# All loads of the adjacency issued by GpSimd instead of SyncE, in a 1-core graph layer kernel

## What was changed

The block of GpSimd issues the loads of the adjacency, all 55 of them, in the same order, with the same waits and semaphores as before, after it has built the identity. They so go through GpSimd's software queue, in which the descriptors are written by GpSimd. SyncE keeps the loads of u and x. The stores stay with ScalarE.

```diff
--- before.py
+++ after.py
@@ -139,23 +139,6 @@
         def _(sp):
             sp.dma_start(xd_flat[:, :], u_rows[:, :]).then_inc(u_loaded, 16)
             sp.dma_start(xc_flat[:, :], x_rows[:, :]).then_inc(x_loaded, 16)
-            for s in range(SLOTS):
-                sp.dma_start(adj_ring[:, s * SLOT:(s + 1) * SLOT], adj_tiles[s]).then_inc(adj_loaded[s], 16)
-            with sp.Fori(1, MAIN // SLOTS) as r:
-                for s in range(SLOTS):
-
-                    sp.wait_ge(tile_used, (r - 1) * SLOTS + s + 1)
-                    sp.dma_start(adj_ring[:, s * SLOT:(s + 1) * SLOT],
-                                 adj_tiles[r * SLOTS + s]).then_inc(adj_loaded[s], 16)
-
-            first = 0
-            for n, (at, width, used) in enumerate(LAST):
-
-                sp.wait_ge(tile_used, used)
-                sp.dma_start(adj_ring[:, at:at + width],
-                             adj_last[first:first + P * width].rearrange("(p c) -> p c", p=P)
-                             ).then_inc(last_loaded[n], 16)
-                first += P * width
 
         @block.gpsimd
         def _(pool):
@@ -163,6 +146,23 @@
             pool.wait_ge(ident_zero, 1)
             nc.gpsimd.affine_select(out=ident[:, :], in_=ident[:, :], compare_op=ALU.not_equal, fill=1.0,
                                     base=0, pattern=[[-1, P]], channel_multiplier=1).then_inc(ident_ready, 1)
+            for s in range(SLOTS):
+                pool.dma_start(adj_ring[:, s * SLOT:(s + 1) * SLOT], adj_tiles[s]).then_inc(adj_loaded[s], 16)
+            with pool.Fori(1, MAIN // SLOTS) as r:
+                for s in range(SLOTS):
+
+                    pool.wait_ge(tile_used, (r - 1) * SLOTS + s + 1)
+                    pool.dma_start(adj_ring[:, s * SLOT:(s + 1) * SLOT],
+                                   adj_tiles[r * SLOTS + s]).then_inc(adj_loaded[s], 16)
+
+            first = 0
+            for n, (at, width, used) in enumerate(LAST):
+
+                pool.wait_ge(tile_used, used)
+                pool.dma_start(adj_ring[:, at:at + width],
+                               adj_last[first:first + P * width].rearrange("(p c) -> p c", p=P)
+                               ).then_inc(last_loaded[n], 16)
+                first += P * width
 
         def multiply(pe, at, blocks, first, width):
 
```

## The program it belongs to

```
keep   = (u >= 0.1)                       # u: 8192 x 64, f32
x_drop = x * keep / (1.0 - 0.1)           # x: 8192 x 64, f32
y      = x + matmul(adj, x_drop)          # adj: 8192 x 8192, f32, 256 MiB
out    = (y - mean(y)) / sqrt(var(y) + 1e-5)   # over the 64 columns of each row
```

## Where the time went without the edit

| | |
|---|---|
| time, median of 3 runs | 647.86 us (647.54 to 647.97) |
| the profiled execution: its time, its span | 647.95 us, 646.2 us |
| TensorE matmul busy | 508.4 us (79%) |
| VectorE, ScalarE busy | 38.8 us, 37.7 us |
| GpSimd busy | 0.7 us |
| DMA: bytes moved, mean rate over the span | 274.89 MB, 425 GB/s |
| chain that ended last | DMA 67%, PE 32% |

### Profiler output for the unedited kernel

The page is one execution under the profiler, slowest core; times in us unless marked ns, Lnnn a source line. Parts: engine busy times, 40 slices in busy tenths (PEclk is TensorE's granted clock), DMA queues, the critical chain, the costliest instruction groups (busy, mean ns, idle before and its releaser), DMA issues.

```text
span 646.2 us, 6234 instructions
## 1 busy us (share of the span) xinstructions
PE 508.4 (79%) x2906; PEld 217.7 (34%) x2906; DVE 38.8 (6%) x42; ACT 37.7 (6%) x56; POOL 0.7 (0%) x6
## 2 busy tenths in 40 slices
PE   0286888787879787877978797778798879867997
PEld 0132333233334332333433343233333323222356
DVE  3920000000000000000000000000000000000000
ACT  0000020002002000200200020010002000100001
POOL 0000000000000000000000000000000000000000
PEclk9998988979989897989889798998898979888999
DMA  9999999999999999999999999999999999999995
GB/s 375 426 430 438 436 438 436 438 433 426 427 423 430 435 438 438 438 435 429 429 429 423 438 435 438 438 435 432 426 432 423 435 435 438 441 427 419 422 422 228
DMA packets 8794, 274.89 MB, mean 425 GB/s; under 512 B 1232, under 2 KB 1488, under 8 KB 2256
## 3 DMA queue, kind: packets, MB, share of 16 engines
q1 hardware_dynamic: 8208, 272.63, 98.0%
q10 hardware_dynamic: 576, 2.10, 0.8%
HBM read 272.63 MB, written 2.10 MB: 425 GB/s over the span
## 4 chain that ended last, share of the span: by engine, by line
DMA 67%; PE 32%; SPq 0%; issue 0%; ACT 0%; DVE 0%
DMA adj_ring<-adj_tiles 56%; PE acc L172 30%; DMA adj_ring<-adj_last 11%; PE acc L194 1%; PE z L180 1%; PE z L186 0%; SPq L148 0%; PE z L202 0%; SPq L141 0%; SPq L143 0%; SPq L140 0%; SPq L155 0%; ACT sq L270 0%; ACT std L273 0%; DVE y L313 0%
## 5 line engine op out<-in xcount | busy, mean ns | idle before, releaser
L172 PE MATMUL acc<-adj_ring,xd 128*64 128x384 f32 (+1 forms) x2560 | 476.5, 535 | 132.9 <-DMA adj_ring<-adj_tiles 121.2
L172 PEld LDWEIGHTS acc<-adj_ring,xd 128*64 128x64 f32 x2560 | 191.8, 147 | 411.4 <-issue 256.0
L299 DVE TENSOR_REDUCE sq_sum<-sq 128x6 f32<-128x384 f32 (+1 forms) x10 | 5.7, 566 | 570.3 <-ACT sq L260 570.3
L258 ACT COPY aggT<-acc 128x384 f32<-128x384 f32 (+1 forms) x10 | 4.9, 489 | 579.0 <-PE acc L172 579.0
L194 PE MATMUL acc<-adj_ring,xd 128*64 128x128 f32 x252 | 15.1, 276 | 1.7 <-DMA adj_ring<-adj_last 1.7
L194 PEld LDWEIGHTS acc<-adj_ring,xd 128*64 128x64 f32 x252 | 13.7, 137 | 3.4 <-DMA adj_ring<-adj_last 2.6
L258 ACT ACT_TABLE_LOAD x9 | 11.5, 1283 | 1.2 <-DVE eps L317 1.1
L263 ACT ACT_TABLE_LOAD x9 | 11.5, 1283 | 0.2
L180 PE MATMUL z<-xc,ident 128*128 (+1 forms) x20 | 9.3, 549 | 0.0
L186 PEld LDWEIGHTS z<-ident,aggT 128*128 128x128 f32 x62 | 7.7, 191 | 3.3 <-ACT aggT L258 3.2
L186 PE MATMUL z<-ident,aggT 128*128 128x128 f32 x62 | 8.7, 277 | 0.0
(11 more groups left out here) (20 smaller groups left out, 7.8 us busy)
## 6 DMA issues: line engine op xcount, KB each, us to landing
adj_ring<-adj_tiles SPq DMA_DIRECT2D x36, 6144.0 KB, 32.7
adj_ring<-adj_last SPq DMA_DIRECT2D x3, 6144.0 KB, 33.3
adj_ring<-adj_last SPq DMA_DIRECT2D x2, 4096.0 KB, 26.6
adj_ring<-adj_last SPq DMA_DIRECT2D x3, 2048.0 KB, 27.3
adj_ring<-adj_last SPq DMA_DIRECT2D x2, 1536.0 KB, 26.7
xd<-u SPq DMA_DIRECT2D x1, 2048.0 KB, 7.8
xc<-x SPq DMA_DIRECT2D x1, 2048.0 KB, 12.2
out<-xc ACTq DMA_DIRECT2D x1, 1728.0 KB, 23.2
```

The lines of the kernel that those rows point to most:

```text
L172: last = nc.tensor.matmul(acc[h * D:(h + 1) * D, 0:width], xd[:, first + b, :], adj_ring[:, col:col + width], start=(first + b == 0), stop ...
L258: nc.scalar.copy(aggT[:, 0:width], acc[:, 0:width]).then_inc(acc_copied, 1)
L299: nc.vector.tensor_reduce(sq_sum[:, 0:cb], sq[:, 0:cb], AX.X, ALU.add).then_inc(sq_summed, 1)
```

## Forecast, written ahead of the run

The prediction took the kernel to be bound by its transfers, at 431 GB/s. It added 9 us of idle DMA engines to 648 us for 657 us, 8 in 10 between 647.5 and 668.

## Measured

Run time went up by 1.3%.

The kernel takes 655.79 us (655.02 to 657.38, 4 runs) against 647.72 us (647.54 to 647.97, 4 runs) of the kernel before: a ratio of 1.013, 95% interval 1.0117 to 1.0142, or 8.1 us more. The profiled execution took 656.35 us, with a span of 654.7 us.

The account below looks back on a forecast made before the run.

Parts of the forecast that it names:

- the wait for x at the start: Start of the kernel: u and x share the engines with the adjacency, so DMA engines idle from 56 to 65 us.
- the middle would not change: Middle of the kernel: same bytes, buffers and waits; loads issued about two ahead hide slower issue, so little effect.
- queues share by whole rows: Start of the kernel: with rows of 16 KB against 48, u and x end after some 16.8 MB.
- x was put at 39 us: Start of the kernel: u and x, 4.2 MB, would end at about 39 us; before, x landed at 13.5 us.
- The first tile was put at 11.9 us: Start of the kernel, after xd is whole: PE needs 11.9 us for the first tile.
- the forecast 64: Start of the kernel: xd whole at 52 us, first slot free at 64, against 40.1 us before.
- The case against: Start: smaller pieces or late software queue land x before about 30 us; time stays 648 us; within 0.2% 0.15, faster 0.08.

## Afterwards

### Why the prediction was right

**The main cause is the wait for x at the start.** When the adjacency's loads leave SyncE's queue, u and x no longer go ahead of the first three tiles but share the DMA engines with them. x lands at 35.1 us instead of 13.4, `xd` and so the first matmul come late, the first slot of the ring is loaded again at 62.85 instead of 40.07 us, and the DMA engines, which bound the kernel, start next to nothing from 55 to 64 us (2 GB/s there, against 437 before) and stand still for 7.6 us of it. The time rose by 8.1 us. The experiments tie it down from both sides. In the table the engines stand still from the end of the last row of a load to the start of the next one, by the packet records of the traces (a packet is one piece of a transfer, with its own record; the windows count it where it starts):

| what was run | x landed, us | engines still, us | time, us |
|---|---|---|---|
| the kernel before, one hardware queue | 13.4 | none | 647.7 |
| everything on GpSimd's queue, u and x first | 14.3 | none | 648.5 |
| the change, first three tiles in rows of 16 KB | 20.8 | none | 648.5 |
| the change | 35.1 | 56.5 to 64.1 | 655.8 |
| u and x on ScalarE's, adjacency on SyncE's hardware queue | 43.3 | 57.2 to 71.6 | 662.8 |
| the change, u and x in rows of 8 KB | 53.2 | 56.3 to 81.4 | 673.8 |

Once x is later than the engines can cover, the time follows it: x 8.2 us later cost 7.0 us more, and 18.1 us later 18.0 us more. The engines stood still for 7.6, 14.4 and 25.0 us, and the time rose by 8.1, 15.2 and 26.1 us.

**That the middle would not change was right.** The prediction held that a load is issued about two loads ahead, so a slower issue is hidden. Issuing one load occupies GpSimd for 0.53 us, SyncE for 0.33 us; a 6144 KB tile landed 31.9 us after its issue, against 32.7 before, and the rate after the idle stretch is 432 GB/s, as before.

**That queues share by whole rows was right.** The prediction took the share from a store late in the kernel, during which 5.7 bytes moved for each of its own, while the row lengths, 13.5 KB against 48 KB, ask for 4.6; it then went by the row lengths, 48 KB against 16 KB. The time from u's landing to x's, times 431 GB/s, over the 2.1 MB of x, gives the bytes that moved for each byte of x: 19.5 us or 4.0 with rows of 48 KB against 16 (the same with two hardware queues), 9.8 us or 2.0 with 16 against 16, and 34.1 us or 7.0 with 48 against 8. The row lengths ask for 4, 2 and 7. The packet records show the turns themselves: each packet of a load is one whole row, 49,152 bytes of a tile and 16,384 of u or x, and between the last row of u and the last row of x 128 rows of x and 128 rows of the adjacency ended, after the change and with two hardware queues alike. The Trainium skill, "DMA: Bandwidth & Descriptors", section "Queues, rings and completion order", says that each engine takes turns between queues, a whole packet at a time; this trace agrees, 128 packets to 128. The same page of the Trainium skill, section "SWDGE vs HWDGE vs iDMA", gives packets of preferably at most 4096 B; the packets here had up to 49,152 B, and the measurement decides.

**Sizes were off, partly in opposite directions.** x was put at 39 us, which is 16.8 MB at 431 GB/s from the first microsecond on with both queues starting together, and it came at 35.1. They did not start together: by the packet records u's first row started at 1.9 us and the adjacency's at 5.9, and 1.1 of u's 2.1 MB had moved by then. Each byte of it spared three of the adjacency, about 7.5 us at 431 GB/s (an estimate). With u and x on ScalarE's queue and the adjacency on SyncE's it was the other way round: the adjacency's first row started at 1.8 us and u's 2.4 us later, and x came at 43.3 us, which is the 39 us with both added. Why the second queue waited so long was not isolated. The first tile was put at 11.9 us, as before, and took 13.9 us (48.90 to 62.8), because TensorE's first matmuls ran at half pace for 5.5 us instead of 2.8. So the slot was free at 62.8 us instead of the forecast 64, the engines stood still for 7.6 us instead of 9, and the time came out 1.2 us under the forecast of 657 us. That it came so near is partly luck: the sum had no head start in it, and the slow first tile took back 2.0 of the 3.9 us by which x came early.

**The case against did not occur.** It was that the software queue cuts its loads into smaller pieces or starts late enough for x to land before about 30 us. It did start late, its first row 4.0 us after u's, but not by enough, and its rows were taken whole. It did happen once the rows of the first three tiles were cut by hand to 16 KB: x landed at 20.8 us, and the kernel took 648.5 us.

**What stays open.** In the three slower kernels the time rose by 0.5 to 1.1 us more than the engines stood still, and 0.9 us were left in the two kernels without an idle stretch (everything on GpSimd's queue, and the first three tiles in rows of 16 KB). Where these came from was not isolated.

### What to carry to other kernels

A queue is also an order: here the small loads that the first computation needs landed first (13.4 us) while they stood in the same queue as the bulk, and not when they stood in another (35.1 and 43.3 us). If they must stand in another, look at the row lengths, since in every run here two queues were served a row each in turn, and cut the rows of the bulk that is in flight with them (648.5 us here) or hold the bulk back (not run here). To see whether such a delay costs anything, compare the time when the first buffer comes free with the time when the transfers issued ahead run out; in these runs only what lay beyond was paid, and then nearly one for one, since transfers bound the kernel.

### What the runs showed of the hardware

The software queue fed the engines as fully as the hardware queue: 433 GB/s from 100 to 600 us with every load on it, against 432 before, and about 0.9 us in 648 for the whole launch.

TensorE's first matmuls after a long wait took twice as long as the later ones. The first tile after the change in windows, its matmul line alone (us, PE and PEld with instructions, PEclk, DMA share, GB/s):

```profile
50.00:52.00 2.00, 2.00 (x8) 0.72 (x6) 1.00 0.91 393
52.00:54.00 2.00, 2.00 (x8) 0.72 (x6) 1.00 0.96 418
...
56.00:58.00 2.00, 2.00 (x16) 0.85 (x12) 1.00 0.00 0
```

8 instructions in 2 us became 16. The granted clock is listed as 1.00 (the 2.4 GHz level) all along, but that is no reading: the trace's clock records begin only at 54.4 us, where the pace doubles, and at 30.7 us in the kernel before. There the first tile and a later tile, for which a record exists, go at the same pace, 6 instructions in a microsecond:

```profile
29.00:30.00 1.00, 1.00 (x6) 0.28 (x4) 1.00 0.68 295
```

```profile
60.00:61.00 1.00, 1.00 (x6) 0.34 (x4) 0.00 (x0) 0.00 (x0) 0.00 (x0) 0.50 0.11 49
```

The second is listed as 0.50, the 1.2 GHz level, after TensorE had waited for 5.5 us; so by their pace the first matmuls ran at that level too.

TensorE had done nothing for 48.9 us before the first tile of the change, which took 13.9 us, where a tile at full pace takes 10.5; before the change, after 28 us of nothing, it took 11.9. The length of the wait does not decide it: after 67.0 us of nothing, with u and x in rows of 8 KB, the first tile took 13.2 us.
